# A context block kernel: GpSimd adds in two steps of 1024 columns, and in the first sample three chunks' second half goes to GpSimd and ScalarE

## The chip, the cores and the metric

The kernel runs on one core of one Trainium2 chip. The metric is device time in microseconds (us): the median of the runs shown. The core's engines are named as the profile names them: PE (TensorE matmul), DVE (VectorE), ACT (ScalarE), POOL (GpSimd), SP (SyncE, which here only issues DMAs, in order).

## What is computed

`x` has 16 samples of 256 channels and 128 x 128 positions in float32, 268 MB. For each sample a softmax over the 16384 positions weighs them into one vector of 256 channels, that vector goes through a 256 x 256 matrix, and the result is added to every position.

```python
xf = x.reshape(n, c, h * w)
logits = jnp.einsum('ncs,c->ns', xf, w1) + b1
attn = jax.nn.softmax(logits, axis=-1)
pooled = jnp.einsum('ncs,ns->nc', xf, attn)
ctx = jnp.einsum('oc,nc->no', w2, pooled) + b2
return x + ctx[:, :, None, None]
```

So every byte of `x` is read once and every byte of the output is written once, but no position of a sample can be written before all positions of that sample have been read.

## The kernel before

**Tiles.** The 256 channels are two halves of 128 partitions, h = 0 and h = 1. A sample's 16384 positions are 8 groups of 2048 columns. A group with both halves is 2.097 MB and is one load and one store. The tile `xs` has 13 slots, one group each: group j (0 to 127, sample j // 8) lies in slot j mod 13, is loaded there, added to in place and stored from there. So at most 5 groups of the next sample can be resident beside the 8 of the one being worked on. In this text load j and store j mean group j.

**SP's order.** SP issues all loads of `x` and all stores, in one order that is written out by hand (lines 188 to 199): first loads 0 to 12, then for each j store j, and behind it any load k with k - 13 + `queued(k)` <= j, which waits until store k - 13 has landed. `queued` is 2, and 1 in the last sample: so load 13 stands behind store 2, load 19 behind store 8, load 20 behind store 9. A store waits for the adds on both halves of its group (`wait_added`). An instruction of SP that waits holds back all that stand behind it. Load 12 waits for the transposition of W2, whose rows and identity matrix lie in slot 12 until then.

**Logits and pooling.** A sample is worked on in chunks of 1024 columns (the first and last chunk of sample 0 and the last chunk of the last sample are halved to 512, which makes 18 chunks in sample 0). For a chunk, PE makes the logits in PSUM (line 245); DVE adds the bias and finds the minimum of the negated logits (`chunk_min`, line 336); ACT makes the exponentials into `exps`, which has two buffers (`chunk_exp`, line 287); DVE multiplies the first half of `x` by them and sums (line 344), then the second half, in place over the exponentials (line 347). DVE runs chunk i's minimum before chunk i - 1's two products. ACT's exponentials of chunk i wait until the first product of chunk i - 1 is done. PE's logits wait for a free one of three PSUM buffers. Both products read two tiles from SBUF; the minimum reads one, from PSUM.

**The end of a sample.** DVE combines the chunks (`finish_pool`), PE multiplies by W2 (line 255), DVE makes `context` (line 374). From there the sample's 8 groups can be added to and stored: ACT adds the first half (line 300; a few groups at once, the others one by one after every second exponential of the next sample, so ACT's adds go at the pace of DVE's chunks), DVE the second half of groups 0 and 1 (`add_urgent`, line 381), POOL the second half of groups 2 to 7, 2048 columns at a time (line 212), once DVE's are done. PE's first logits of the next sample stand behind the multiplication by W2.

**W2** is transposed by PE after chunk 10 of sample 0 (line 221) and copied from PSUM by DVE behind chunk 10's products (line 329).

## Time and profile before

| | us |
|---|---|
| median of 3 runs | 1296.64 |
| lowest and highest | 1295.69 and 1297.03 |
| the profiled execution, its own time | 1296.94 |
| its span, first to last instruction | 1294.2 |
| DVE busy | 1123.9 |
| PE busy | 998.8 |
| ACT busy | 557.6 |
| POOL busy | 544.2 |

The page shows the DMA engines busy in nearly all of the 40 slices of the span, at 425 to 429 GB/s in most of them, and lower in the first seven and the last two. Durations below are from the profiled execution. In a timeline a row with x4 merges four instructions, and what stands in brackets is how long the engine sat idle before it and what ended that.

### The profile page before, as it was taken

How to read it: one execution, taken by the hardware profiler on the slowest of the kernel's cores; microseconds unless marked ns; L12 is line 12 of the kernel's file. 1: busy time of each engine (PE TensorE's matmuls, PEld its weight loads, DVE VectorE, ACT ScalarE, POOL GpSimd, SP SyncE). 2: the span in 40 equal slices, each digit the busy share in tenths (PEclk: the TensorE clock that was granted, in tenths of full speed). 3: DMA queues.
4: the chain of work that ended last, by engine and by line, in shares of the span. 5: the costliest groups of instructions: out<-in, count | busy, mean ns of one | idle time of the engine just before them, and what ended most of it. 6: DMA issues, size and time to landing. Idle time of an engine off the chain costs nothing.

```text
span 1294.2 us, 7776 instructions
## 1 busy us (share of the span) xinstructions
PE 998.8 (77%) x2192; PEld 429.8 (33%) x2192; DVE 1123.9 (87%) x1733; ACT 557.6 (43%) x663; POOL 544.2 (42%) x102
## 2 busy tenths in 40 slices
PE   8978677896868877777877878878688787887830
PEld 4433333433333333333333333333333333333310
DVE  6979799797989979799797998979889798997960
ACT  2344335353443535435353444534435344353551
POOL 0064280824609064280723709145090550906327
PEclk9989899897989989899898888989899898998975
DMA  9989899999999999999999999999999999999989
GB/s 360 420 318 406 339 414 408 426 409 427 428 425 427 426 425 427 427 426 427 427 426 427 428 425 428 426 428 427 427 427 426 429 425 428 426 427 422 424 343 405
DMA packets 76106, 537.64 MB, mean 415 GB/s; under 512 B 5152, under 2 KB 5408, under 8 KB 15136
## 3 DMA queue, kind: packets, MB, share of 16 engines
q1 hardware_dynamic: 75104, 536.89, 99.2%
q10 hardware_dynamic: 960, 0.26, 0.1%
q8 instruction: 17, 0.28, 0.1%
q14 instruction: 25, 0.20, 0.0%
HBM read 268.70 MB, written 268.44 MB: 415 GB/s over the span
## 4 chain that ended last, share of the span: by engine, by line
DVE 40%; DMA 32%; PE 14%; POOL 5%; issue 4%; ACT 3%; POOLq 0%; SPq 0%; DVEq 0%; ACTq 0%
DVE products L344 18%; DMA xs<-in_x_dram 17%; DMA out_dram<-xs 15%; DVE logits L336 12%; PE logits L245 11%; DVE exps L347 10%; POOL xs L212 5%; PE mapped L255 2%; ACT exps L287 2%; ACT xs L300 1%; POOLq L77 0%; DVE pools L362 0%; DVE smalls L354 0%; DVE xs L381 0%; SPq L152 0%
## 5 line engine op out<-in xcount | busy, mean ns | idle before, releaser
L245 PE MATMUL logits<-xs,neg_w 128*128 128x512 f32 x2048 | 968.3, 630 | 123.8 <-ACT exps L287 84.0
L212 POOL TENSOR_SCALAR xs<-xs,context 128x2048 f32<-128x2048 f32 x96 | 543.5, 5671 | 741.1 <-DVE xs L381 741.1
L245 PEld LDWEIGHTS logits<-xs,neg_w 128*128 128x128 f32 x2048 | 399.9, 201 | 679.4 <-issue 489.8
L287 ACT ACTIVATE exps<-logits,neg_max 128x1024 f32<-128x1024 f32 (+1 forms) x259 | 286.0, 1104 | 629.8 <-DVE products L344 586.2
L344 DVE SCALAR_TENSOR_TENSOR products<-xs,exps 128x1024 f32<-128x1024 f32 (+1 forms) x259 | 476.6, 1840 | 3.2 <-ACT exps L287 3.2
L336 DVE TENSOR_SCALAR_CACHE_REDUCE logits<-logits,neg_b 128x1024 f32<-128x1024 f32 (+1 forms) x259 | 329.6, 1273 | 86.4 <-PE logits L245 86.4
L347 DVE SCALAR_TENSOR_TENSOR exps<-xs,exps 128x1024 f32<-128x1024 f32 (+1 forms) x259 | 311.8, 1204 | 0.0
L300 ACT ACTIVATE xs<-xs,context 128x2048 f32<-128x2048 f32 x128 | 252.5, 1991 | 76.9 <-DVE context L374 76.9
L255 PE MATMUL mapped<-pooled,w2T 128*128 128x1 f32 x128 | 29.4, 351 | 126.5 <-DVE pools L362 126.5
L255 PEld LDWEIGHTS mapped<-pooled,w2T 128*128 128x128 f32 x128 | 28.5, 328 | 139.3 <-issue 139.3
L287 ACT ACTIVATION_READ_ACCUMULATOR exps<-logits,neg_max 128x1 f32 x259 | 49.9, 193 | 0.0
L381 DVE TENSOR_SCALAR xs<-xs,context 128x2048 f32<-128x2048 f32 x32 | 39.7, 1284 | 0.7 <-DVE context L374 0.2
L336 DVE DVE_READ_ACCUMULATOR logits<-logits,neg_b 128x1 f32 x259 | 35.5, 137 | 0.0
L374 DVE SCALAR_TENSOR_TENSOR context<-mapped,smalls,b_cols 128x2 f32<-128x2 f32 x16 | 3.5, 219 | 28.4 <-PE mapped L255 28.4
L344 DVE DVE_READ_ACCUMULATOR products<-xs,exps 128x1 f32 x259 | 20.4, 79 | 0.0
L347 DVE DVE_READ_ACCUMULATOR exps<-xs,exps 128x1 f32 x259 | 20.3, 78 | 0.0
L362 DVE SCALAR_TENSOR_TENSOR pools<-pools,weights 128x16 f32<-128x16 f32 (+2 forms) x32 | 4.4, 174 | 1.7
L294 ACT ACTIVATE weights<-neg_max,smalls 128x16 f32<-128x16 f32 (+2 forms) x16 | 4.7, 296 | 0.0
L322 DVE TENSOR_SCALAR neg_w<-neg_w 128x2 f32<-128x2 f32 x1 | 0.2, 169 | 5.0 <-DMA neg_w<-in_L_conv_w_dram 5.0
L262 PE MATMUL mapped<-xs 128*128 128x128 f32 x12 | 2.9, 434 | 1.5 <-POOL xs L207 1.5
L354 DVE TENSOR_REDUCE smalls<-neg_max 128x1 f32<-128x16 f32 (+2 forms) x16 | 2.7, 170 | 0.5
L262 PEld LDWEIGHTS mapped<-xs 128*128 128x128 f32 x12 | 2.6, 330 | 1.5 <-POOL xs L207 1.5
(15 smaller groups left out, 13.5 us busy)
## 6 DMA issues: line engine op xcount, KB each, us to landing
out_dram<-xs SPq DMA_DIRECT2D x126, 2048.0 KB, 22.0
xs<-in_x_dram SPq DMA_DIRECT2D x110, 2048.0 KB, 24.5
xs<-in_x_dram SPq DMA_DIRECT2D x34, 1024.0 KB, 22.0
out_dram<-xs SPq DMA_DIRECT2D x4, 1024.0 KB, 4.8
xs<-in_x_dram SPq DMA_DIRECT2D x4, 512.0 KB, 9.9
xs<-in_L_conv_w_dram ACTq DMA_DIRECT2D x1, 256.0 KB, 8.4
neg_w<-in_L_conv_w_dram ACTq DMA_DIRECT2D x1, 1.0 KB, 4.3
neg_b<-in_L_conv_b_dram ACTq DMA_DIRECT2D x1, 0.5 KB, 6.7
```

Source lines behind the costliest of these rows:

```text
L212: nc.gpsimd.tensor_scalar(to_add(n, g, 1), to_add(n, g, 1), context[:, n % ROUND, 1:2], None, ALU.add).then_inc(second_half_added, 1)
L245: last = nc.tensor.matmul(logits[:, c % LOGIT_BUFS, lo - first:lo - first + BANK], neg_w1[:, h:h + 1].to_broadcast([P, P]), resident(n, lo ...
L255: last = nc.tensor.matmul(mapped[:, oh:oh + 1], w2T[:, ch, oh * P:(oh + 1) * P], pooled[:, n % ROUND, ch:ch + 1], start=(ch == 0), stop=(c ...
L262: nc.tensor.matmul(mapped[:, 0:P], identity, identity, start=True, stop=True)
L287: nc.scalar.activation(exps[:, c % EXP_BUFS, 0:end - first], logits[:, c % LOGIT_BUFS, 0:end - first], ACT.Exp, bias=neg_max[:, i:i + 1], ...
L294: nc.scalar.activation(weights[:, 0:many], neg_max[:, 0:many], ACT.Exp, bias=neg_top[:, r:r + 1], scale=-1.0).then_inc(weights_ready, 1)
L300: nc.scalar.activation(to_add(n, g, 0), to_add(n, g, 0), ACT.Identity, bias=context[:, n % ROUND, 0:1], scale=1.0).then_inc(first_half_add ...
L336: nc.vector.tensor_scalar(y, y, neg_b1[:, 0:1], None, ALU.add, ALU.min, accum_out=neg_max[:, i:i + 1]).then_inc(min_ready, 1)
L344: nc.vector.scalar_tensor_tensor(out=products[:, 0:end - first], in0=resident(n, first, end, 0), scalar=1.0, in1=weighing, op0=ALU.mult, o ...
L347: nc.vector.scalar_tensor_tensor(out=weighing, in0=resident(n, first, end, 1), scalar=1.0, in1=weighing, op0=ALU.mult, op1=ALU.mult, accum ...
L362: last = nc.vector.scalar_tensor_tensor(out=pools[:, h, 0:many], in0=pools[:, h, 0:many], scalar=1.0, in1=weights[:, 0:many], op0=ALU.mult ...
L381: nc.vector.tensor_scalar(to_add(n, g, 1), to_add(n, g, 1), context[:, n % ROUND, 1:2], None, ALU.add).then_inc(urgent_half_added, 1)
```

## The change

GpSimd's add of a group's second half becomes two instructions of 1024 columns, of which the second signals. In sample 0 the second products of chunks 4, 8 and 12 leave DVE: POOL multiplies the second half of `x` by the exponentials in place, as soon as DVE's first product of that chunk is done, and ACT sums what POOL wrote by an activation with an accumulator, behind the exponentials of the next chunk; the exponentials of chunk i + 2 wait for that sum. The transposition of W2 moves behind sample 0's last logits and its copy behind DVE's last minimum of sample 0; W2 and the identity now lie in the second 1024 columns of slot 12, so load 12 is cut in two and only its second part waits for the transposition. Load 0 is cut in four pieces of 512 columns instead of 512, 512 and 1024. `queued` is 1 for loads 13 to 19 and 0 for load 20: load 13 stands behind store 1 and load 19 behind store 7, and load 20 stands behind store 7 as well and waits for that same store to land. `add_urgent` takes groups 0 to 2 in sample 0 and all 8 groups in the last sample, where POOL adds nothing.

```diff
--- before.py
+++ after.py
@@ -18,17 +18,16 @@
     CHUNK = 1024
     PIECE = 1024
     GROUP = 2048
+    BANKS = GROUP // BANK
     GROUPS = H * W // GROUP
     TOTAL = SAMPLES * GROUPS
     SLOTS = 13
     LOGIT_BUFS = 3
     EXP_BUFS = 2
     ROUND = 2
-    URGENT = 2
     WARM_UPS = 6
     DONE = 16
     LAST = SAMPLES - 1
-    W2_AT = 10
 
 
 
@@ -50,9 +49,22 @@
     out_v = out.rearrange("n (h p) a b -> p n h (a b)", p=P)
 
 
+    SHARED = (4, 8, 12)
+
+    def shared(n, i):
+        return n == 0 and i in SHARED
+
+
 
     def load_in_pieces(j):
-        return j < 2 or j % GROUPS == GROUPS - 1
+        return j in (1, SLOTS - 1) or j % GROUPS == GROUPS - 1
+
+
+    def urgent(n):
+        return 3 if n == 0 else GROUPS if n == LAST else 2
+
+    def urgent_before(n):
+        return sum(urgent(i) for i in range(n))
 
 
     def store_by_halves(j):
@@ -63,10 +75,13 @@
 
 
     def queued(j):
-        return 1 if j >= LAST * GROUPS else 2
+        if j == SLOTS + GROUPS - 1:
+            return 0
+        return 1 if j < SLOTS + GROUPS or j >= LAST * GROUPS else 2
+
 
     def turn(j):
-        return j // SLOTS + 1
+        return j // SLOTS + (j % SLOTS > 0)
 
     def second_pieces(j):
         return sum(1 for i in range(j % SLOTS, j + 1, SLOTS) if load_in_pieces(i))
@@ -98,8 +113,8 @@
         pooled = sb("pooled", [P, ROUND, HALVES])
         context = sb("context", [P, ROUND, HALVES])
 
-        w2_rows = xs[:, SLOTS - 1, 0, 0:HALVES * C].rearrange("p (h c) -> p h c", h=HALVES)
-        identity = xs[:, SLOTS - 1, 1, 0:P]
+        w2_rows = xs[:, SLOTS - 1, 0, PIECE:PIECE + HALVES * C].rearrange("p (h c) -> p h c", h=HALVES)
+        identity = xs[:, SLOTS - 1, 1, PIECE:PIECE + P]
 
         logits = ctx.enter_context(nc.psum_tensor("logits", [P, LOGIT_BUFS, CHUNK], F32))
         transposed = ctx.enter_context(nc.psum_tensor("transposed", [P, HALVES, C], F32))
@@ -115,7 +130,7 @@
         b1_negated = sem("b1_negated")
         w2_transposed = sem("w2_transposed")
         w2_copied = sem("w2_copied")
-        first_bank_loaded = sem("first_bank_loaded")
+        bank_loaded = [sem(f"bank_loaded{b}") for b in range(BANKS)]
         slot_loaded = [sem(f"slot_loaded{s}") for s in range(SLOTS)]
         second_loaded = [sem(f"second_loaded{s}") for s in range(SLOTS)]
         last_bank_loaded = sem("last_bank_loaded")
@@ -132,6 +147,8 @@
         pooled_ready = sem("pooled_ready")
         mapped_ready = sem("mapped_ready")
         context_ready = sem("context_ready")
+        shared_multiplied = sem("shared_multiplied")
+        shared_summed = sem("shared_summed")
         first_half_added = sem("first_half_added")
         urgent_half_added = sem("urgent_half_added")
         second_half_added = sem("second_half_added")
@@ -154,12 +171,16 @@
 
             def load(j):
                 s = j % SLOTS
+                if j == 0:
+                    for b in range(BANKS):
+                        piece(j, b * BANK, (b + 1) * BANK, bank_loaded[b])
+                    return
                 if not load_in_pieces(j):
                     piece(j, 0, GROUP, slot_loaded[s])
                     return
-                if j == 0:
-                    piece(j, 0, BANK, first_bank_loaded)
-                piece(j, BANK if j == 0 else 0, PIECE, slot_loaded[s])
+                piece(j, 0, PIECE, slot_loaded[s])
+                if j == SLOTS - 1:
+                    sp.wait_ge(w2_transposed, HALVES * HALVES)
                 piece(j, PIECE, GROUP - BANK if j == TOTAL - 1 else GROUP, second_loaded[s])
                 if j == TOTAL - 1:
                     piece(j, GROUP - BANK, GROUP, last_bank_loaded)
@@ -167,10 +188,10 @@
             def wait_added(n, g, h):
                 if h == 0:
                     sp.wait_ge(first_half_added, n * GROUPS + g + 1)
-                elif g < URGENT:
-                    sp.wait_ge(urgent_half_added, n * URGENT + g + 1)
+                elif g < urgent(n):
+                    sp.wait_ge(urgent_half_added, urgent_before(n) + g + 1)
                 else:
-                    sp.wait_ge(second_half_added, n * (GROUPS - URGENT) + g - URGENT + 1)
+                    sp.wait_ge(second_half_added, n * GROUPS - urgent_before(n) + g - urgent(n) + 1)
 
             def store(j):
                 n, g = divmod(j, GROUPS)
@@ -186,8 +207,6 @@
                 sp.dma_start(out_v[:, n, :, cols], xs[:, s]).then_inc(slot_stored[s], DONE)
 
             for j in range(SLOTS):
-                if j == SLOTS - 1:
-                    sp.wait_ge(w2_transposed, HALVES * HALVES)
                 load(j)
             following = SLOTS
             for j in range(TOTAL):
@@ -206,11 +225,19 @@
             pool.wait_ge(identity_zeroed, 1)
             nc.gpsimd.affine_select(out=identity, in_=identity, compare_op=ALU.not_equal, fill=1.0, base=0,
                                     pattern=[[-1, P]], channel_multiplier=1).then_inc(identity_made, 1)
+            for i in SHARED:
+                first, end = chunks(0)[i]
+                pool.wait_ge(first_half_pooled, i + 1)
+                nc.gpsimd.tensor_tensor(exps[:, i % EXP_BUFS, 0:end - first], resident(0, first, end, 1),
+                                        exps[:, i % EXP_BUFS, 0:end - first], ALU.mult).then_inc(shared_multiplied, 1)
             for n in range(SAMPLES):
-                pool.wait_ge(urgent_half_added, (n + 1) * URGENT)
-                for g in range(URGENT, GROUPS):
-                    nc.gpsimd.tensor_scalar(to_add(n, g, 1), to_add(n, g, 1), context[:, n % ROUND, 1:2], None,
-                                            ALU.add).then_inc(second_half_added, 1)
+                if urgent(n) < GROUPS:
+                    pool.wait_ge(urgent_half_added, urgent_before(n + 1))
+                for g in range(urgent(n), GROUPS):
+                    for lo in range(0, GROUP, PIECE):
+                        part = to_add(n, g, 1)[:, lo:lo + PIECE]
+                        last = nc.gpsimd.tensor_scalar(part, part, context[:, n % ROUND, 1:2], None, ALU.add)
+                    last.then_inc(second_half_added, 1)
 
         @block.tensor
         def _(pe):
@@ -225,8 +252,8 @@
             def wait_loaded(n, at):
                 g, at = divmod(at, GROUP)
                 j = n * GROUPS + g
-                if j == 0 and at < PIECE:
-                    pe.wait_ge(first_bank_loaded if at == 0 else slot_loaded[0], DONE)
+                if j == 0:
+                    pe.wait_ge(bank_loaded[at // BANK], DONE)
                 elif at == 0:
                     pe.wait_ge(slot_loaded[j % SLOTS], DONE * turn(j))
                 elif at == PIECE and load_in_pieces(j):
@@ -266,7 +293,7 @@
                     map_pooled(n - 1)
                 for i in range(len(chunks(n))):
                     chunk_logits(n, i)
-                    if n == 0 and i == W2_AT:
+                    if n == 0 and i == len(chunks(0)) - 1:
                         transpose_w2()
             map_pooled(LAST)
 
@@ -284,9 +311,18 @@
                 act.wait_ge(min_ready, c + 1)
                 if c > 0:
                     act.wait_ge(first_half_pooled, c)
+                if shared(n, i - EXP_BUFS):
+                    act.wait_ge(shared_summed, SHARED.index(i - EXP_BUFS) + 1)
                 nc.scalar.activation(exps[:, c % EXP_BUFS, 0:end - first], logits[:, c % LOGIT_BUFS, 0:end - first], ACT.Exp,
                                      bias=neg_max[:, i:i + 1], scale=-1.0,
                                      accum_out=sums[:, r, i:i + 1]).then_inc(exp_ready, 1)
+
+            def shared_sum(i):
+                first, end = chunks(0)[i]
+                multiplied = exps[:, i % EXP_BUFS, 0:end - first]
+                act.wait_ge(shared_multiplied, SHARED.index(i) + 1)
+                nc.scalar.activation(multiplied, multiplied, ACT.Identity, scale=1.0,
+                                     accum_out=pools[:, 1, i:i + 1]).then_inc(shared_summed, 1)
 
             def chunk_weights(n):
                 r, many = n % ROUND, len(chunks(n))
@@ -310,6 +346,8 @@
                         act.dma_start(w2_rows, w2.rearrange("(h p) c -> p h c", p=P)).then_inc(w2_loaded, DONE)
                         with nc.allow_non_contiguous_dma(reason="256 biases"):
                             act.dma_start(b2_cols[:, :], b2.rearrange("(h p) -> p h", p=P)).then_inc(b2_loaded, DONE)
+                    if shared(n, i - 1):
+                        shared_sum(i - 1)
                     if n > 0 and i % 2 == 1 and lead + i // 2 < GROUPS:
                         add_context(n - 1, lead + i // 2)
                 chunk_weights(n)
@@ -344,6 +382,8 @@
                 nc.vector.scalar_tensor_tensor(out=products[:, 0:end - first], in0=resident(n, first, end, 0), scalar=1.0,
                                                in1=weighing, op0=ALU.mult, op1=ALU.mult,
                                                accum_out=pools[:, 0, i:i + 1]).then_inc(first_half_pooled, 1)
+                if shared(n, i):
+                    return
                 nc.vector.scalar_tensor_tensor(out=weighing, in0=resident(n, first, end, 1), scalar=1.0,
                                                in1=weighing, op0=ALU.mult, op1=ALU.mult,
                                                accum_out=pools[:, 1, i:i + 1]).then_inc(chunk_pooled, 1)
@@ -357,7 +397,8 @@
             def finish_pool(n):
                 r, many = n % ROUND, len(chunks(n))
                 dve.wait_ge(weights_ready, n + 1)
-                dve.wait_ge(chunk_pooled, chunks_before(n + 1))
+                dve.wait_ge(chunk_pooled, chunks_before(n + 1) - len(SHARED))
+                dve.wait_ge(shared_summed, len(SHARED))
                 for h in range(HALVES):
                     last = nc.vector.scalar_tensor_tensor(out=pools[:, h, 0:many], in0=pools[:, h, 0:many], scalar=1.0,
                                                           in1=weights[:, 0:many], op0=ALU.mult, op1=ALU.mult,
@@ -377,7 +418,7 @@
 
             def add_urgent(n):
                 dve.wait_ge(context_ready, n + 1)
-                for g in range(URGENT):
+                for g in range(urgent(n)):
                     nc.vector.tensor_scalar(to_add(n, g, 1), to_add(n, g, 1), context[:, n % ROUND, 1:2], None,
                                             ALU.add).then_inc(urgent_half_added, 1)
 
@@ -389,8 +430,8 @@
                     if i == many - 1:
                         top(n)
                     chunk_pool(n, i - 1)
-                    if n == 0 and i == W2_AT + 1:
-                        copy_w2T()
+                if n == 0:
+                    copy_w2T()
                 chunk_pool(n, many - 1)
                 finish_pool(n)
                 add_urgent(n)
```

## Rows read from the trace of the kernel before

**Rows 1.** From the page: the span, and what moved to and from memory.

```profile
span 1294.2 us, 7776 instructions
...
HBM read 268.70 MB, written 268.44 MB: 415 GB/s over the span
```

**Rows 2.** Windows: stretch, length, busy us by engine, PE clock, DMA share, GB/s.

```profile
70.00:76.00 6.00, 4.20 (x11) 2.88 (x12) 4.03 (x14) 2.12 (x3) 0.00 (x0) 0.50 0.06 23
118.00:148.00 30.00, 21.53 (x50) 8.62 (x48) 29.78 (x54) 12.03 (x20) 0.00 (x0) 0.95 1.01 427
148.00:156.00 8.00, 6.53 (x15) 3.94 (x16) 4.18 (x12) 3.90 (x2) 1.76 (x1) 0.55 0.31 127
156.00:166.00 10.00, 10.00 (x24) 4.37 (x23) 7.07 (x9) 2.64 (x5) 10.00 (x3) 1.00 0.99 345
152.00:154.00 2.00, 2.00 (x4) 0.80 (x3) 2.00 (x2) 2.00 (x2) 0.00 (x0) 0.50 0.00 0
```

**Rows 3.** Timeline of SP's DMA issues: start, length, line, tensors, count.

```profile
120.21 0.38 SPq L186 DMA_DIRECT2D out_dram<-xs  x1
127.12 0.37 SPq L152 DMA_DIRECT2D xs<-in_x_dram  x1
153.69 0.38 SPq L186 DMA_DIRECT2D out_dram<-xs  x1
154.12 0.47 SPq L152 DMA_DIRECT2D xs<-in_x_dram  x1
...
167.68 0.38 SPq L186 DMA_DIRECT2D out_dram<-xs  x1
...
179.28 0.38 SPq L186 DMA_DIRECT2D out_dram<-xs  x1
```

**Rows 4.** Chain that ended last in the first 80 us: start, length, what.

```profile
25.34 1.35 DVE logits L336 x2
...
28.92 1.26 DVE logits L336 x2
30.18 1.09 DVE products L344 x2
31.27 1.15 DVE exps L347 x2
...
49.96 0.60 DVE w2T L329
...
61.05 1.27 DVE logits L336 x2
```

**Rows 5.** Timeline of PE in sample 0.

```profile
21.62 20.84 PE L245 MATMUL logits<-xs,neg_w 128*128 128x512 f32 x48 [0.49 <-DMA xs<-in_x_dram]
...
42.74 20.77 PE L245 MATMUL logits<-xs,neg_w 128*128 128x512 f32 x48
```

**Rows 6.** Timeline of POOL: two adds of 2048 columns, beside chunks of samples 1 and 4.

```profile
82.02 5.44 POOL L212 TENSOR_SCALAR xs<-xs,context 128x2048 f32<-128x2048 f32 x1
314.98 5.44 POOL L212 TENSOR_SCALAR xs<-xs,context 128x2048 f32<-128x2048 f32 x1
```

**Rows 7.** Timeline of DVE: the first product beside those two adds.

```profile
83.41 3.39 DVE L344 SCALAR_TENSOR_TENSOR products<-xs,exps 128x1024 f32<-128x1024 f32 x1
...
317.65 2.11 DVE L344 SCALAR_TENSOR_TENSOR products<-xs,exps 128x1024 f32<-128x1024 f32 x1
```

**Rows 8.** Timeline of ACT: one chunk's exponentials.

```profile
27.87 1.11 ACT L287 ACTIVATE exps<-logits,neg_max 128x1024 f32<-128x1024 f32 x1 [2.90 <-DVE products L344]
```

**Rows 9.** Timeline of DVE: the context of sample 0.

```profile
73.75 0.22 DVE L374 SCALAR_TENSOR_TENSOR context<-mapped,smalls,b_cols 128x2 f32<-128x2 f32 x1 [1.80 <-PE mapped L255]
```

**Rows 10.** Windows at the end, columns as in rows 2.

```profile
1248.00:1252.00 4.00, 1.84 (x8) 1.78 (x8) 2.04 (x11) 1.05 (x1) 0.00 (x0) 0.50 0.13 53
1254.00:1292.00 38.00, 0.00 (x0) 0.00 (x0) 0.00 (x0) 12.20 (x7) 32.09 (x6) 0.50 1.01 419
```

**Rows 11.** Timeline of SP: the first two stores of the last sample.

```profile
1252.26 1.06 SPq L182 DMA_DIRECT2D out_dram<-xs  x2
```

## The prediction

> **What bounds the kernel now.** I read the page's totals first, then the windows by stage, then SP's order, then the chain of the first 80 us. 268.70 MB are read and 268.44 MB written [rows 1]; in an undisturbed stretch the DMA engines move 427 GB/s at a share of 1.01 [rows 2]. 537.1 MB at that rate are 1258 us of the span of 1294.2, so the kernel is bound by its transfers, and what it can still lose is the 36 us in which they don't run at full rate. The next thing to see is where these are. Three places concern this change. From 70 to 76 the share is 0.06: all 13 slots are loaded and nothing may be stored before the context of sample 0, which is made at 73.75 [rows 2, 9]. From 148 to 156 the rate is 127 and from 156 to 166 it is 345 [rows 2]: store 7 was issued at 120.21 and the load behind it at 127.12, then SP issued nothing until store 8 at 153.69, with load 19 behind that at 154.12 [rows 3]. Loads 19 and 20 had a free slot long before; they only stand behind stores 8 and 9, which need the context of sample 1. And from 1248 to 1252 the share is 0.13, before the last sample's first stores at 1252.26 [rows 10, 11]. Everything between is at full rate or nearly, so what an engine gains there comes to nothing.
>
> **The order of loads.** With `queued` 1 and 0, loads 13 to 20 stand among stores 0 to 7. These are 16 transfers of 2.097 MB, 4.91 us each at 427 GB/s, 78.6 us. They begin at 76, so they last until 154.6 at the earliest; store 8 was ready at 153.69. The hole from 148 closes. What it was worth: 8 us x (1 - 127/427) = 5.6 and 10 x (1 - 345/427) = 1.9, in sum 7.5 as a mean over the 16 engines. But the end is set by the engine that is last; all of them stood still only from about 152 to 154, 2.0 [rows 2]. Bounds: 2.0 and 7.5. I take 6, nearer to the mean, since the slow restart after 156 falls on all. What the moved loads wait for: load 13 now holds back store 2 until store 0 has landed, load 14 store 3, and so on. When store k lands, load k + 12 and store k + 1 are still queued, 9.8 us of work, so no wait of SP empties the queue: nothing. Load 20 waits for store 7 with store 8 behind it; load 19 covers that: nothing, unless load 19 has already ended, then some 2 us.
>
> **The start.** Load 0 in four pieces brings chunk 2's first half sooner, but PE's stream that leads to the context starts at 21.62 behind the landing of load 2 [rows 5], which stays: nothing. The second part of load 12 waits for the transposition behind sample 0's last logits, at about 63.5 (PE's second stream ends there [rows 5]), while the loads before it run until about 68 (all end at about 70, where the share falls [rows 2], less 2.5 for the piece): nothing, and if the cover were gone, up to 2.5 us of a stage that waits for the context anyway.
>
> **The context of sample 0.** DVE takes 1.26 + 1.09 + 1.15 = 3.50 us a chunk [rows 4]. PE's stream of 48 matmul records is six chunks in 20.84, the last 0.2 of it the pipeline's end: 3.43 a chunk, and it has no hole [rows 5]. So PE is as good as a bound, and this is the point of the first sample. The change takes three times 1.15 = 3.45 off DVE, but DVE's minimum of chunk 15 can't come before PE's logits: 25.34 + 10 x 3.43 = 59.64, against 61.05 before [rows 4]. That is 1.4, of which the copy of W2 (0.60 [rows 4]) that leaves the middle is a part. At the end the copy costs 0.60 less the 0.3 that DVE idles there: the best case is a context 1.1 us earlier.
>
> Against that stands the shared port. DVE's first product, 1.09 when alone [rows 4], took 3.39 beside a GpSimd add that began at 82.02, and 2.11 beside one that began at 314.98; it came 1.39 and 2.67 us into the add, and ended 4.78 us into it both times [rows 6, 7]. So a GpSimd add of 5.44 us keeps DVE's two-input products out for its first 3.6 us and lets them run in the rest.
>
> The Trainium skill, page SBUF — State Buffer, section Who interferes with whom, says that the pair of ports is an exclusive lock that its holder keeps for the whole instruction. This trace doesn't agree: both products ended 0.66 us before the add did. By the rule each multiplication would keep DVE out for its whole length, which is the slower rival below.
>
> How long GpSimd takes to multiply 1024 columns with two inputs no row shows. Lower end: half the one-input add of 2048, 2.7 us, of which 1.8 keep DVE out. Upper end: as many elements are read as in that add, 5.44 and 3.6. I take some 3 and 2.3, nearer to the lower, since as few columns are computed and written. GpSimd starts when the first product ends, and DVE then runs a minimum (1.26, PSUM, no contention) before its next product. At 1.8 the minimum covers it and the context is 0.8 earlier. At 2.3 DVE waits 0.1, 0.4 and 0.8 us at the three places, nearly what it saves: 0. At 3.6 it falls back by 1.5 to 1.7 us each time, and ACT adds to it: its sum (about as long as the 1.11 of an exponential [rows 8]) and the next exponential stand in a row behind GpSimd's 5.44 and come 1 us late each time; in all the context comes 4 + 3.2 = 7.2 later. From 76 on the transfers have no slack, so this shifts the end one for one. Taken: 0, bounds -0.8 and +7.2.
>
> **Adds by 1024.** GpSimd shares the same port time in smaller portions. Either DVE's two products run through behind each other and GpSimd waits (DVE waits 0.6 us a chunk in place of 2.3), or they alternate (2.3 as before). In both, a group's second half takes 8 to 12 us beside DVE, its store is due every 9.8, and the first six groups have some 13 us to spare: nothing. The third add on DVE in sample 0 (1.2) lies where DVE waits for PE's first logits of sample 1: nothing. In the last sample all eight adds on DVE are some 10 us, beside stores that take 40 at 419 GB/s [rows 10]; the stores follow one another without a hole before, so this gives nothing but a surer order. An earlier last context helps little: until 1252 a few engines are still at old stores (share 0.13), and the new ones start at 1252.26. Taken 0.5, bounds 0 and 1.
>
> **Sum.** The profiled execution took 1296.94, span and 2.7 around it, 0.3 above the median. 1296.64 - 6 - 0 - 0.5 = 1290.1, as forecast 1290.
>
> **Rivals.**
> The multiplication is near its upper end: 2 to 7 us of the gain are given back, 1292 to 1297. For it: a second input must be read through the same port. Against: half the columns.
> GpSimd's halves don't free DVE, and the hole moves: store 10 came 14.0 us behind store 8 and store 11 another 11.6 [rows 3], because ACT's adds keep DVE's pace, where transfers need 9.8. Stores 10 to 12 would then come 4.2 + 1.8 + 1.8 = 7.8 late, less the 3 to 6 us that the transfers are behind by then: 2 to 5 us idle, 1292 to 1295. So the smaller adds would not do what they are for.
> GpSimd's halves do free DVE: no store waits, the whole 7.5 is gained, the context is 0.8 earlier, and the last one 1: 1286 to 1288.
> Slower: the port is kept for the whole 5.44 of each multiplication in sample 0. DVE falls back 3.3, 3.5 and 3.4 us at chunks 4, 8 and 12 less what little it saves, the context comes 9.3 later: 1299.4. It decides from a hold of some 4 us, where the loss passes 6.5. Against it: the add lets DVE in after two thirds.
>
> **Chances.** Forecast (1288 to 1292) 0.50; upper multiplication 0.20; moved hole 0.12; freed DVE 0.12; slower 0.06. A difference under 0.2%, 2.6 us, can hardly be told from none. Faster by more than that, under 1294.0: 0.48 + 0.05 + 0.08 + 0.12 = 0.73. Slower, over 1299.2: 0.05. Within: 0.22. The range leaves out the slower rival and the ends of two others: 1284.5 to 1296.5, and takes in both bounds of the multiplication but its last 0.7.
>
> **What the profile after would show.** The rate from 140 to 166 at 427, with loads 19 and 20 issued before store 8: the main step. Wrong if there is a hole at 160 to 190 instead. The context of sample 0 at 73 to 75; after 76 wrong, and then the products behind chunks 4, 8 and 12 are over 2.5 us long. DVE's products beside GpSimd's adds at 1.8 instead of 3.4 would be the freed DVE. The last stores at 1252 less what the order gained, no more. If the hole is closed and the time is the same, late DMA engines set the end, and the means of the windows misled me.

## The result and the profile after

The changed kernel takes 1288.12 us (median of ten runs, 1286.75 to 1293.04) beside 1296.76 for the kernel before (1295.52 to 1297.85) on the same chip: a ratio of 0.9944, with 0.9933 to 0.9955 as its interval. The medians lie 8.6 us apart; by the ratio, in which the four runs above 1290 count too, the change gains 7.3 us (5.8 to 8.7). 1290.0 was forecast. The number came out nearly as forecast, but by luck: the term that carries it is another than the one that the sum put there. The smaller adds, costed at nothing, bring all of it, as far as the runs can tell, and the order of the loads, costed at 6, is not needed beside them.

First two groups of the page of before, which don't stand above: DVE's first product and GpSimd's adds (instructions, busy us, mean ns, idle before).

```profile
L344 DVE SCALAR_TENSOR_TENSOR products<-xs,exps 128x1024 f32<-128x1024 f32 (+1 forms) x259 | 476.6, 1840 | 3.2 <-ACT exps L287 3.2
L212 POOL TENSOR_SCALAR xs<-xs,context 128x2048 f32<-128x2048 f32 x96 | 543.5, 5671 | 741.1 <-DVE xs L381 741.1
```

The same from the page after, with its span and busy times. The profiled execution took 1292.15, one of the slower of the ten.

```profile
span 1290.3 us, 7871 instructions
...
PE 999.1 (77%) x2192; PEld 438.5 (34%) x2192; DVE 973.1 (75%) x1734; ACT 561.2 (43%) x669; POOL 598.6 (46%) x187
...
L239 POOL TENSOR_SCALAR xs<-xs,context 128x1024 f32<-128x1024 f32 x178 | 590.8, 3338 | 560.6 <-DVE xs L422 560.6
...
L374 DVE TENSOR_SCALAR_CACHE_REDUCE logits<-logits,neg_b 128x1024 f32<-128x1024 f32 (+1 forms) x259 | 331.2, 1279 | 240.2 <-PE logits L272 240.1
...
L382 DVE SCALAR_TENSOR_TENSOR products<-xs,exps 128x1024 f32<-128x1024 f32 (+1 forms) x259 | 317.6, 1226 | 2.9 <-ACT exps L316 2.9
```

DVE's first product fell from 1840 to 1226 ns. Alone it takes 1.22, as this one ahead of GpSimd's first add (timeline of before):

```profile
51.68 1.22 DVE L344 SCALAR_TENSOR_TENSOR products<-xs,exps 128x1024 f32<-128x1024 f32 x1
```

So beside GpSimd's adds it now waits for next to nothing: 259 x 0.614 = 159 us of DVE's time are free. What of this reaches the end is to be seen in the stages (windows, columns as in [rows 2]):

```profile
70.00:76.00 6.00, 4.56 (x12) 3.04 (x13) 4.04 (x14) 2.36 (x2) 0.00 (x0) 0.50 0.19 77
148.00:156.00 8.00, 8.00 (x20) 3.61 (x19) 6.92 (x11) 4.23 (x6) 8.00 (x4) 1.00 1.00 418
156.00:166.00 10.00, 10.00 (x24) 4.37 (x23) 10.00 (x19) 5.02 (x8) 10.00 (x4) 1.00 1.00 367
166.00:202.00 36.00, 28.44 (x61) 11.90 (x60) 27.19 (x47) 16.80 (x20) 17.33 (x5) 0.91 1.01 415
```

The hole of 148 to 166 is nearly closed: 127 and 345 GB/s [rows 2] have become 418 and 367, and of the 7.5 us lost there 1.6 remain. In windows of 60 us from 60 to 300 the kernel before moves 356, 373, 417 and 417 GB/s, the changed one 360, 416, 420 and 425. Against 427 that is 10.0 + 7.6 + 1.4 + 1.4 = 20.4 us lost before, and 9.4 + 1.5 + 1.0 + 0.3 = 12.2 after: 8.2 us, of which the hole gives 6.0; two smaller holes, of 202 to 230 (408 GB/s) and 260 to 300 (413), close with it, to 428 and 424. From 300 to 1140 both run at 427. So 8.2 us are gained by 300, though this execution ends only 4.8 us before the profiled one of before: it loses the rest again from 1160 on (last section). SP's issues show why (timeline, columns as in [rows 3]):

```profile
131.79 0.37 SPq L169 DMA_DIRECT2D xs<-in_x_dram  x1
132.26 0.80 SPq L207 DMA_DIRECT2D out_dram<-xs  x1
141.59 10.16 SPq L169 DMA_DIRECT2D xs<-in_x_dram  x2
151.85 3.25 SPq L207 DMA_DIRECT2D out_dram<-xs  x3
```

Store 7 goes out at 132, loads 19 and 20 at 141.6 and 151.4, store 8 right behind. SP has no pause such as that from 127.12 to 153.69 [rows 3]. Two things could have done this, the order, or the context of sample 1, which is now made at 140.76 instead of 151.41; only the runs below can say which.

### The profile page after: what moved, and what is told of

Same layout as the page of the kernel before. It is cut to its first block and busy times, and to the rows that moved or that the text cites. A ratio compares the mean times of both kernels' runs of the same rounds, so it can differ in the third digit from the quotient of the medians.

```text
span 1290.3 us, 7871 instructions
## 1 busy us (share of the span) xinstructions
PE 999.1 (77%) x2192; PEld 438.5 (34%) x2192; DVE 973.1 (75%) x1734; ACT 561.2 (43%) x669; POOL 598.6 (46%) x187
## 5 line engine op out<-in xcount | busy, mean ns | idle before, releaser
L239 POOL TENSOR_SCALAR xs<-xs,context 128x1024 f32<-128x1024 f32 x178 | 590.8, 3338 | 560.6 <-DVE xs L422 560.6
L272 PEld LDWEIGHTS logits<-xs,neg_w 128*128 128x128 f32 x2048 | 408.7, 203 | 677.9 <-issue 645.1
L374 DVE TENSOR_SCALAR_CACHE_REDUCE logits<-logits,neg_b 128x1024 f32<-128x1024 f32 (+1 forms) x259 | 331.2, 1279 | 240.2 <-PE logits L272 240.1
L382 DVE SCALAR_TENSOR_TENSOR products<-xs,exps 128x1024 f32<-128x1024 f32 (+1 forms) x259 | 317.6, 1226 | 2.9 <-ACT exps L316 2.9
L422 DVE TENSOR_SCALAR xs<-xs,context 128x2048 f32<-128x2048 f32 x39 | 48.1, 1284 | 0.7 <-DVE context L415 0.2
L374 DVE DVE_READ_ACCUMULATOR logits<-logits,neg_b 128x1 f32 x259 | 37.0, 143 | 0.0
L231 POOL TENSOR_TENSOR exps<-xs,exps 128x1024 f32<-128x1024 f32 x3 | 7.0, 2346 | 49.8 <-DVE products L382 49.8
L324 ACT ACTIVATE exps<-exps 128x1024 f32<-128x1024 f32 x3 | 3.2, 1059 | 3.5 <-POOL exps L231 3.5
```

Of the source, the lines that this page charges most:

```text
L231: nc.gpsimd.tensor_tensor(exps[:, i % EXP_BUFS, 0:end - first], resident(0, first, end, 1), exps[:, i % EXP_BUFS, 0:end - first], ALU.mult ...
L239: last = nc.gpsimd.tensor_scalar(part, part, context[:, n % ROUND, 1:2], None, ALU.add)
L272: last = nc.tensor.matmul(logits[:, c % LOGIT_BUFS, lo - first:lo - first + BANK], neg_w1[:, h:h + 1].to_broadcast([P, P]), resident(n, lo ...
L374: nc.vector.tensor_scalar(y, y, neg_b1[:, 0:1], None, ALU.add, ALU.min, accum_out=neg_max[:, i:i + 1]).then_inc(min_ready, 1)
L382: nc.vector.scalar_tensor_tensor(out=products[:, 0:end - first], in0=resident(n, first, end, 0), scalar=1.0, in1=weighing, op0=ALU.mult, o ...
L422: nc.vector.tensor_scalar(to_add(n, g, 1), to_add(n, g, 1), context[:, n % ROUND, 1:2], None, ALU.add).then_inc(urgent_half_added, 1)
```

## The experiments

Two theories stood on the gain. A, the prediction's: the order of the loads closes the hole, the smaller adds are nothing. B, its rival of the freed DVE: with adds by 1024 DVE makes the second context some 11 us earlier, and that closes the hole, whatever the order. The kernels were taken in groups, each beside runs of the kernel before on the same chip; the medians of these lie at 1295.9 to 1297.3, and the ratio of each row is to its own group's.

| kernel | median us | lowest to highest (runs) | ratio, interval |
|---|---|---|---|
| order alone | 1294.31 | 1293.24 to 1297.76 (10) | 0.9974 to 0.9993 |
| adds by 1024 alone | 1289.16 | 1287.58 to 1290.68 (4) | 0.9926 to 0.9956 |
| both edits, nothing else | 1286.57 | 1285.34 to 1287.57 (4) | 0.9906 to 0.9935 |
| both edits, nothing else, again | 1289.35 | 1285.18 to 1293.01 (6) | 0.9920 to 0.9957 |
| change, again | 1287.75 | 1285.57 to 1289.36 (5) | 0.9915 to 0.9939 |
| change, old order | 1285.81 | 1284.64 to 1286.98 (4) | 0.9900 to 0.9925 |
| change, nothing shared | 1291.32 | 1287.26 to 1294.37 (5) | 0.9951 to 0.9982 |
| change, last adds on GpSimd | 1287.39 | 1285.88 to 1292.21 (6) | 0.9919 to 0.9949 |
| adds by 1024 in sample 0 alone | 1287.99 | 1286.83 to 1291.19 (5) | 0.9927 to 0.9954 |
| change, four shared, copy on ACT | 1286.74 | 1285.46 to 1288.59 (5) | 0.9910 to 0.9935 |
| change, adds 1536 + 512 | 1288.59 | 1287.17 to 1290.01 (2) | 0.9918 to 0.9955 |
| change, adds 1280 + 768 | 1287.64 | 1286.72 to 1292.69 (7) | 0.9926 to 0.9950 |

### The order alone

The kernel before with the new `queued`:

```diff
-        return 1 if j >= LAST * GROUPS else 2
+        if j == SLOTS + GROUPS - 1:
+            return 0
+        return 1 if j < SLOTS + GROUPS or j >= LAST * GROUPS else 2
```

> The kernel before with the new order of loads alone (queued 1 for loads 13 to 19, 0 for load 20). Theory of the prediction: the order of loads is the gain, so this alone takes about 6 us off: 1290 to 1292. Rival (the hole moves): DVE still waits 2.3 us a chunk beside GpSimd, so stores 10 to 12 come 11.6 us apart and the transfers stand still after 160 instead: 1292 to 1296.

It gains 2.2 us (0.9 to 3.4), not 6. Its windows, as above:

```profile
148.00:156.00 8.00, 6.91 (x14) 3.90 (x15) 3.80 (x12) 3.90 (x2) 2.14 (x1) 0.50 1.01 423
156.00:166.00 10.00, 10.00 (x25) 4.45 (x24) 6.77 (x9) 3.03 (x5) 10.00 (x3) 0.99 1.00 388
166.00:202.00 36.00, 31.00 (x67) 12.51 (x66) 36.00 (x47) 16.01 (x19) 21.93 (x4) 0.95 0.97 366
```

The hole at 148 is full, and 166 to 202 falls to 366 GB/s, where the kernel before has 424: of the 7.5 us lost there before, 1.0 remain by the same sum (at 156 to 166), and 36 x (424 - 366) / 427 = 4.9 of the 6.5 gained are lost again. SP's timeline shows what the stores wait for:

```profile
178.90 0.37 SPq L188 DMA_DIRECT2D out_dram<-xs  x1
179.32 0.46 SPq L154 DMA_DIRECT2D xs<-in_x_dram  x1
190.50 0.37 SPq L188 DMA_DIRECT2D out_dram<-xs  x1
```

They follow 11.6 us apart, two of DVE's chunks of 5.8 (in the trace of before, first products at 166.74 and 172.54), where a load and a store need 9.8. That is the rival of the moved hole.

### The adds alone

The kernel before with the adds in two parts:

```diff
-                    nc.gpsimd.tensor_scalar(to_add(n, g, 1), to_add(n, g, 1), context[:, n % ROUND, 1:2], None,
-                                            ALU.add).then_inc(second_half_added, 1)
+                    for lo in range(0, GROUP, PIECE):
+                        part = to_add(n, g, 1)[:, lo:lo + PIECE]
+                        last = nc.gpsimd.tensor_scalar(part, part, context[:, n % ROUND, 1:2], None, ALU.add)
+                    last.then_inc(second_half_added, 1)
```

> The kernel before with GpSimd's adds in two steps of 1024 columns alone. Theory of the prediction: adds nothing by itself, 1296 to 1297. Rival (freed DVE): DVE's products beside GpSimd take 1.2 us as when alone, so the context of sample 1 comes about 140 instead of 151.6, store 8 is ready while stores and loads of sample 0's time are still under way, and the hole from 148 to 156 closes without the new order: 1288 to 1291.

1289.16: the whole gain, with the old order. Its windows, and then the context of sample 1 from DVE's timeline:

```profile
148.00:156.00 8.00, 8.00 (x20) 3.59 (x19) 6.10 (x11) 4.22 (x6) 8.00 (x3) 1.00 1.01 428
156.00:166.00 10.00, 10.00 (x24) 4.37 (x23) 10.00 (x17) 5.43 (x7) 10.00 (x4) 1.00 1.01 426
```

```profile
140.17 0.22 DVE L376 SCALAR_TENSOR_TENSOR context<-mapped,smalls,b_cols 128x2 f32<-128x2 f32 x1 [1.79 <-PE mapped L257]
```

There is no hole at all. With the context at 140.17 store 8 goes out at 142.46, before the transfers run dry at 148.

### Both together, and nothing else of the change

The two edits above in one kernel, run in two groups.

> The kernel before with both, the order of loads and the adds by 1024. Theory of the prediction: as e1 alone, 1290 to 1292. Freed DVE: as e2 alone, since both close the same hole and it can be closed only once: 1287 to 1291. If the two gains add up instead (6 and 6), under 1285.

> The kernel before with the adds by 1024 and the order of loads and nothing else of the change, beside the whole change on the same chip. Theory A: 1285 to 1288 with a spread under 3 us, so 1 to 3 us under the whole change: what is left of the change (first sample and last sample) costs time. Theory B: its median within 1 us of the whole change, and now and then a run above 1290: what is left of the change is worth nothing either way. The step of the prediction by which the last sample's adds on DVE bring 0.5 us would have it 0.5 above the whole change.

> The changed kernel once more, unaltered, as the yardstick for the three kernels beside it. Its ten runs so far lie in two groups, 1286.8 to 1288.6 and 1291 to 1293, and its profiled one (1292.2) lost about 5 us between 1160 and 1225, where the transfers ran at 377 to 386 GB/s. Theory A (the spread belongs to what the change does beside the adds by 1024 and the order: sharing, pieces, the last sample's adds on DVE): the spread comes back here, and in the kernel without sharing it was there too (1287.3 to 1294.4), but the kernel with adds by 1024 and the order alone stays within 1285 to 1288. Theory B (the spread is of the DMA engines, whatever the kernel): both show it.

In the first group its runs ended at 1287.57 at the latest; in the second they spread from 1285.18 to 1293.01, as those of the changed kernel had before. Beside it there the changed kernel gave 1287.75. The two can't be told apart: what is left of the change, in the first sample and in the last, is worth nothing that shows, and the spread belongs to no part of it. Nor does the order show beside the adds: on the first group's chip the two edits took 2.6 us less than the adds alone (1286.57 against 1289.16), in the second group, where the adds alone did not run, 1289.35.

### The change with the old order

```diff
-        if j == SLOTS + GROUPS - 1:
-            return 0
-        return 1 if j < SLOTS + GROUPS or j >= LAST * GROUPS else 2
+        return 1 if j >= LAST * GROUPS else 2
```

> The changed kernel with the old order of the loads: a load waits until two stores are queued behind its slot's own, in the first samples too. The prediction's step (the order closes the hole, 6 us of 148 to 166): 6 us slower than the whole change, near 1294, with the hole back. The rival that the adds by 1024 close the hole by themselves, since the second context comes 11 us earlier: the kernel with adds by 1024 alone had no hole at 148 to 156, and the order beside it brought 2.6 us (1289.2 against 1286.6); here 0 to 3 us slower than the whole change, no stretch under 300 GB/s between 148 and 166.

1285.81, no slower than with the new order (1287.75 beside it). Its windows:

```profile
148.00:156.00 8.00, 8.00 (x20) 3.51 (x19) 6.33 (x11) 4.23 (x6) 8.00 (x4) 1.00 1.01 429
156.00:166.00 10.00, 10.00 (x25) 4.47 (x24) 10.00 (x17) 5.21 (x7) 10.00 (x3) 1.00 1.01 428
```

At 156 to 166 it even moves more than the changed kernel's 367: there store 8 stands behind load 20 until 151.9, and with the old order it goes out at 142.93. So beside the smaller adds the order is not needed, and theory A falls.

### Where the adds count: the first sample alone

The kernel before, old order, with adds by 1024 for sample 0 and by 2048 for the fifteen others:

```diff
+                    for lo in range(0, GROUP, PIECE if n == 0 else GROUP):
+                        part = to_add(n, g, 1)[:, lo:lo + (PIECE if n == 0 else GROUP)]
```

> The kernel before with adds by 1024 in the first sample alone, all later samples by 2048, the old order of loads, nothing else of the change. Theory A (the gain is made at one place: the second context comes at 140 instead of 151 us since the first sample's adds no longer slow DVE, and the stores of the second sample then find loads to follow): second context at 140 to 141, no stretch under 400 GB/s at 148 to 156, time 1286 to 1291, as with adds by 1024 throughout. Theory B (DVE must be freed in every sample, or the hole comes back a sample later): a hole of some us at 200 to 240 and 1292 to 1297.

1287.99: twelve adds by 1024, with ninety still by 2048, bring the whole gain, as far as the runs can tell (a ratio of 0.9940, where adds by 1024 throughout have 0.9941). Context and windows:

```profile
139.72 0.22 DVE L376 SCALAR_TENSOR_TENSOR context<-mapped,smalls,b_cols 128x2 f32<-128x2 f32 x1 [1.79 <-PE mapped L257]
```

```profile
148.00:156.00 8.00, 8.00 (x20) 3.61 (x19) 6.86 (x9) 3.39 (x5) 8.00 (x2) 1.00 1.01 426
156.00:166.00 10.00, 7.38 (x17) 2.86 (x16) 10.00 (x11) 2.75 (x5) 10.00 (x3) 1.00 1.01 424
```

DVE is busy 1109.9 us here, nearly as long as before (1123.9). So of the 159 us that the whole change frees only those ahead of the second context count, which comes 11.7 earlier here; from then on the transfers set the pace. The stores of sample 1 are no faster here: stores 10 to 12 go out at 155.97, 167.57 and 179.18, 11.6 apart as before. But each comes 11.7 earlier, store 8 at 142.00 already, and 166 to 202 still moves 413 GB/s. The same 11.6 cost 4.9 us in the order alone, where store 8 went out at 153.3.

### What the first sample's sharing does

The change with `SHARED = ()`, so that DVE does all products of sample 0:

> The changed kernel with DVE making all products of sample 0 again (no chunk goes to GpSimd and ACT). Theory of the prediction: PE bounds the first sample and the shared port eats what DVE is spared, so the context of sample 0 comes within 0.5 us of the changed kernel's 73.4 and the time is that of the changed kernel within 1 us. Rival (the sharing is what brings the context forward): context 3 us later and the time 3 us longer.

The first context comes at 73.15, with sharing at 73.39. The time of 1291.32 is the highest of the kernels with smaller adds, but no stage of its profile (1287.26, taken in the lowest of its runs) is behind the changed kernel's, so whether sharing brings some of the 3 us in another way stays open. Against it: the two edits alone share nothing either, and gave 1286.57 on the same chip and 1289.35 on another. In the changed kernel GpSimd's three multiplications and, second, DVE's product behind each read (timelines):

```profile
27.90 2.35 POOL L231 TENSOR_TENSOR exps<-xs,exps 128x1024 f32<-128x1024 f32 x1 [26.45 <-DVE products L382]
...
55.91 2.35 POOL L231 TENSOR_TENSOR exps<-xs,exps 128x1024 f32<-128x1024 f32 x1 [11.65 <-DVE products L382]
```

```profile
29.89 1.43 DVE L382 SCALAR_TENSOR_TENSOR products<-xs,exps 128x1024 f32<-128x1024 f32 x1
...
43.63 1.70 DVE L382 SCALAR_TENSOR_TENSOR products<-xs,exps 128x1024 f32<-128x1024 f32 x1
...
57.36 1.97 DVE L382 SCALAR_TENSOR_TENSOR products<-xs,exps 128x1024 f32<-128x1024 f32 x1
```

Beside 1.22 alone the products wait 0.2, 0.5 and 0.75 us; 0.1, 0.4 and 0.8 were worked out. One experiment asked whether a fourth shared chunk, and W2's copy off DVE, would bring the context forward:

```diff
-    SHARED = (4, 8, 12)
+    SHARED = (4, 8, 12, 14)
...
+                    if n == 0 and i == len(chunks(0)) - 2:
+                        act.wait_ge(w2_transposed, HALVES * HALVES)
+                        nc.scalar.activation(w2T[:, :, :], transposed[:, :, :], ACT.Identity,
+                                             scale=1.0).then_inc(w2_copied, 1)
...
-                if n == 0:
-                    copy_w2T()
```

> The changed kernel with a fourth chunk (number 14) shared between GpSimd and ACT, and W2's copy on ACT, in its pause after the last chunk but one, instead of on DVE. Theory A (in the first sample DVE keeps at PE's heels with or without sharing until PE's last chunks, and the context stands at the end of DVE's backlog, 62.8 to 71 in the changed kernel): copy 0.7 off that backlog, the fourth shared chunk 1.2 less up to 0.8 that the multiply makes the first product wait: first context at 72.0 to 72.6 instead of 73.4, the gap before the first stores 0.8 to 1.4 shorter, the time about 1 us less, which the runs' spread hides. Theory B (PE or ACT sets the context anyhow): 73.2 to 73.6, time unchanged.

The context comes at 73.61, no earlier. The 1.9 us taken off DVE went into three waits, which its timeline shows:

```profile
64.05 2.17 DVE L382 SCALAR_TENSOR_TENSOR products<-xs,exps 128x1024 f32<-128x1024 f32 x1 [0.60 <-ACT exps L316]
...
69.82 0.69 DVE L382 SCALAR_TENSOR_TENSOR products<-xs,exps 128x512 f32<-128x512 f32 x1 [0.29 <-ACT exps L316]
```

0.60 for ACT's exponential, which starts only when DVE's product before it has ended; 0.95 behind the multiplication (2.17 less 1.22); and 0.29 for the last exponential, which started only when the product before it had ended, at 68.91. The kernel before has the same 0.29 at 69.95; in the changed kernel W2's copy on DVE fills it. At the end of the first sample product and exponential take turns, so a shorter DVE only waits longer.

### The last sample's adds on GpSimd

```diff
-        return 3 if n == 0 else GROUPS if n == LAST else 2
+        return 3 if n == 0 else 2
```

> The changed kernel, but in the last sample GpSimd adds the second half of the groups from the third on, by 1024, as in the other samples, instead of DVE. By the prediction's step (0.5 us, 0 to 1, from the gap before the last sample's stores) it is 0.5 us slower than the whole change. If DVE's adds in the last sample are what spreads the runs (theory A's narrow form), the runs above 1290 are gone and its median is 1 to 2 us under the whole change. If neither, both medians lie within 0.5 us.

1287.39 against 1287.75: no difference that can be told, and runs above 1289 are in both, two of six here and one of five there.

### How long an add keeps DVE out

The changed kernel with other cuts of the 2048 columns, 1536 and 512, then 1280 and 768:

```diff
-                    for lo in range(0, GROUP, PIECE):
-                        part = to_add(n, g, 1)[:, lo:lo + PIECE]
+                    for lo, hi in ((0, 3 * BANK), (3 * BANK, GROUP)):
+                        part = to_add(n, g, 1)[:, lo:hi]
```

> The changed kernel, but GpSimd adds 1536 columns and then 512 where it adds 1024 and 1024. It measures how long an add keeps DVE's products out. By the traces of before and of the changed kernel an add of 2048 takes 5.42 us and lets a waiting product in 3.6 after its start; one of 1024 takes 2.82 and no product waits, though one comes 1.05 after its start. By these an add of 1536 takes about 4.1 and one of 512 about 1.5. Fixed tail (the last 1.8 us of an add never keep DVE out, whatever its length): a product that comes under an add of 1536 is let in 2.3 after the add's start, and the adds of 512 keep none out. In proportion (two thirds of the length): 2.7. Whole instruction: 4.1. The time: 1287 to 1294 by the first two, as of the changed kernel or a few us over it, 1294 or more by the third.

> The changed kernel, but GpSimd adds 1280 columns and then 768. It tells apart three readings of how long an add keeps DVE's products out, after a waiting product was let in 3.6 us after the start of an add of 2048 (of 5.4), 3.1 of 1536 (of 4.2) and 1.0 of 1024 (of 2.8), so 1.9, 1.0 and 1.9 us before the end. By parts of 1024 columns, where DVE is kept out until the last part, whole or not, has begun, and what is free is 1.8 ns for each column of the last part and some 0.1: an add of 1280 takes about 3.5 and lets a product in about 0.55 before its end, 2.9 after its start; one of 768 takes about 2.2 and lets it in about 1.4 before its end, 0.7 after its start. By a tail that is 1.0 for any length but multiples of 1024: 2.5 after the start of 1280, 1.2 after that of 768. By a straight line through 1024 and 1536: 2.1 and 0 after the start. The time is as of the changed kernel, 1286 to 1292.

An add and the product that came under it, in the changed kernel (the first row holds two adds, the second of them from 565.24):

```profile
562.41 5.66 POOL L239 TENSOR_SCALAR xs<-xs,context 128x1024 f32<-128x1024 f32 x2
...
565.43 1.99 DVE L382 SCALAR_TENSOR_TENSOR products<-xs,exps 128x1024 f32<-128x1024 f32 x1
```

The same with the cut at 1536:

```profile
307.66 4.16 POOL L239 TENSOR_SCALAR xs<-xs,context 128x1536 f32<-128x1536 f32 x1
309.10 2.92 DVE L382 SCALAR_TENSOR_TENSOR products<-xs,exps 128x1024 f32<-128x1024 f32 x1
```

And at 1280:

```profile
304.62 3.52 POOL L239 TENSOR_SCALAR xs<-xs,context 128x1280 f32<-128x1280 f32 x1
306.22 2.55 DVE L382 SCALAR_TENSOR_TENSOR products<-xs,exps 128x1024 f32<-128x1024 f32 x1
```

A product's end less 1.22 is the time at which it was let in. For 1024 that is 566.20, 0.96 after the add's start; for 1536 310.80, 3.14 after; for 1280 307.55, 2.93 after; for 2048 it was 3.56 [rows 6, 7]. Where an add didn't itself wait, all such pairs in these four traces agree to 0.01 us: 4 of 1024, 17 of 1536, 16 of 1280 and 15 of 2048. The free end of an add is 1.9 us of 2048, 0.6 of 1280, 1.0 of 1536 and 1.9 of 1024. This fits parts of 1024 columns: DVE is kept out for every part but the last (2.60 us, the difference of 5.44 and 2.84), and then for 0.96, 0.54 or 0.33 us of a last part of 1024, 512 or 256. The reading was formed on the three other lengths, and 1280 came out as it said (2.9). A free end of one length, or in proportion to the add, falls: at 1536 these wanted 2.3 and 2.7. Under the second adds, of 512 and 768 columns, no product waited, so the 0.7 that was expected of 768 was not measured. Why the parts are of 1024 no run here shows.

That the hold of 1.0 costs nothing is seen where adds and chunks have fallen into step. An add of the changed kernel in sample 1, and DVE beside it:

```profile
96.21 3.52 POOL L239 TENSOR_SCALAR xs<-xs,context 128x1024 f32<-128x1024 f32 x1
```

```profile
95.79 1.23 DVE L387 SCALAR_TENSOR_TENSOR exps<-xs,exps 128x1024 f32<-128x1024 f32 x1
...
96.94 1.29 DVE L374 TENSOR_SCALAR_CACHE_REDUCE logits<-logits,neg_b 128x1024 f32<-128x1024 f32 x1
...
98.14 1.22 DVE L382 SCALAR_TENSOR_TENSOR products<-xs,exps 128x1024 f32<-128x1024 f32 x1
```

Its 3.52 are 2.84 and 0.68 in which, as its length has it, it waits for DVE's second product. From there, at 96.89, its 0.96 lasts until 97.85, under the minimum, and the next product, at 98.14, takes its 1.22. Of the 246 products that start under an add in this trace 4 wait (last over 1.35 us), of 150 in that of before 75.

The times add one thing: with 1536 + 512 DVE is busy 1096.8 us, the second context comes at 148.09, stores 11 to 14 go out 8.8 us apart, and still the time is 1288.59. Beside the new order that seems to be early enough; 151.03 with stores 11.6 apart, in the order alone, was not. Whether these cuts would do without the new order was not run.

## Why the prediction was right in its number and wrong in its reason

**The bound** held. From 300 to 1140 the rate is 427 in both kernels, and the gain is made in holes before 300, 6.0 of 8.2 us in that of 148 to 166.

**The start** was worth nothing, as taken: 0 to 60 moves 387 GB/s before and 385 after.

**The order of loads**, 6 us with bounds 2.0 and 7.5, is the step that was mis-sized: alone 2.2, and nothing that shows beside the smaller adds. That loads 19 and 20 fill 148 to 154.6 was right. What failed is that the step ended there: the stores of sample 1 go out every 11.6 us and take back 4.9 of the 6.5. The prediction had these numbers in its second rival, at 0.12; the order's gain rested on the stores of sample 1 coming earlier or faster, which the step on the adds denied.

**Adds by 1024**, taken as nothing, is the step that failed. It said that the port time stays the same in smaller portions, so that DVE waits 0.6 or 2.3 us a chunk. The hold does not shrink in proportion: one add of 2048 keeps DVE out for 3.6 us, two of 1024 for 1.0 each. And nearly each 1.0 lies under DVE's minimum, whose mean stays at 1.28 beside the adds (L374 above), so DVE's wait is next to 0 and a chunk takes 3.5 instead of 5.8 us. (The 1.09 of a product alone, which the prediction took, is a step of the chain; the timeline's row has 1.22. With 1.09 the hold of 2048 would be 3.7, with 1.22 it is the 3.6 that was used, so nothing hangs on it.) The rule of the Trainium skill, page SBUF — State Buffer, section Who interferes with whom, that whoever issues first has the shared pair for the whole instruction, disagrees with these adds (3.6 of 5.4, 3.1 of 4.2, 2.9 of 3.5, 1.0 of 2.8 us) and nearly agrees with the multiplication, whose product was let in 2.20 after the start of its 2.35.

So **the rival of the freed DVE** is what happened: it stood at 0.12 with 1286 to 1288, and the medians are 1288.1 and 1287.8. The forecast of 1290 was near by luck: about the right number of us, 6, was credited to the wrong part of the change. With the order costed as that other rival had it and the adds at nothing, it would have read 1292 to 1295.

**The first sample** came as worked out: the multiplication took 2.35 us (about 3 was taken, with 2.7 as the lower end) and held 2.2 (2.3), the waits are 0.2, 0.5 and 0.75, the context stays (73.75, then 73.39; 73.15 without sharing). The rivals of the slow multiplication and of the kept lock, 0.26 together, fell with this.

**The last sample**: 0.5 (0 to 1) is below what the runs can tell. Its first stores go out at 1247.45 in the profiled execution, and at 1242.65 in one of 1287.34, instead of 1252.26 [rows 11]; this is what was gained before.

## What to carry to other kernels

Cut GpSimd's elementwise passes so that the time for which each keeps DVE's two-input products out fits under a DVE instruction that leaves the port alone; 1024 columns did this here, 1280 and 1536 didn't (DVE stays busy 1082.9 and 1096.8 us against 973.1), though beside the new order this cost no time that shows. When several edits aim at one hole, ask of each what the next store or load then waits for: an order that fills the hole is worth little while the work behind it still comes as late, and at the slow engine's pace. And work given to GpSimd from DVE pays only if neither the shared port nor the engine next in the chain takes it back.

## What the runs showed that was not expected

The parts of 1024 columns, above. And the last tenth of the run: kernels with the smaller adds spread over 1285 to 1294 us, whatever else they hold, and the three long executions that were profiled lose time from 1160 on. Windows of two executions of the changed kernel, the one of 1292.15 and one of 1287.34:

```profile
1160.00:1225.00 65.00, 49.42 (x111) 22.29 (x112) 48.67 (x89) 31.10 (x35) 38.89 (x12) 0.92 0.99 384
```

```profile
1160.00:1225.00 65.00, 54.52 (x122) 24.52 (x123) 52.09 (x96) 32.23 (x37) 40.39 (x12) 0.89 1.01 417
```

65 x (417 - 384) / 427 = 5.0 us, against a difference of 4.8. The cut at 1280 ran at 384 there in an execution of 1292.69, the two edits alone at 395 in one of 1291.61 and at 424 in one of 1285.34. No missing load or store is behind it: the DMA share is 0.99 and 1.01 in these windows, so the engines are as busy and move less. Single packets take longer. Of the packets of 8 KB that start between 1160 and 1220, 8.0% take over 0.40 us in the execution of 1292.15, 9.5% in that of 1292.69 and 5.6% in that of 1291.61, but 1.7% in that of 1287.34 and 0.8% in that of 1285.34; the median is 0.31 in all five, and from 300 to 1140 at most 0.2% are so long. What makes them longer no run here shows; it stays open.
